# Feed-forward entry of a graph and mixture-of-experts kernel: order of the first loads, the split of W1, and TensorE's first wait

## The chip, the cores and the metric

One core of one Trainium2 chip runs the whole program. The metric is the device time of one execution in microseconds (us). The core has TensorE (PE in the rows; PEld is its weight load), VectorE (DVE), ScalarE (ACT), GpSimd (POOL) and SyncE (SP), each with an instruction queue of its own; they meet at semaphores. Here SP issues nearly all ordinary DMAs, and POOL the row gathers.

## The reference

`x` has 12500 rows of 256 columns. Two graph attention layers over 212500 edges come first, with a residual; then a feed-forward step with a residual:

```
x = x + gnn(layernorm(x), edges)                  # two attention layers
xn = layernorm(x)
logits = mean(xn over rows) @ Wr + br             # 8 experts, one choice for all rows
w = softmax ... softmax(w * scale); top 2 experts; top_w = softmax of their weights
h = gelu(xn @ W1[e] + b1[e])                      # 256 -> 512, for each chosen expert e
y = h @ W2[e] + b2[e]                             # 512 -> 256
x = x + layernorm(xn + sum over e of top_w[e] * y[e])
```

The router depends on the mean of all rows, so no expert is known before the last row of the graph part; all rows then use the same two experts.

## The kernel before

The graph part handles 106 chunks of edges in each of two layers. Its last chunks store the normalised rows (`xn_d`), the rows with their residual (`x1_d`) and the normalised rows turned by 128 columns (`xT_d`) in DRAM. The column sums stay in PSUM.

The router then runs on DVE with three exponentials on ACT. DVE writes the numbers of the two experts to `sel_i` (L1608, semaphore `r_sel`), and somewhat later the two weights, which one small matmul spreads over the partitions (L852, L1612).

The feed-forward part goes over 25 chunks of 500 rows (`NG` = 25, four blocks of 125). TensorE runs in a format that carries fewer bits than fp32, so each factor is split into a high part (a copy into that format) and a low part (the difference), and three products are added: high by high, high by low, low by high. Per chunk (`ffn_chunk` of each engine):

- ACT splits the turned inputs `fxT` into `x_hi` (`high_x`, L1058), POOL makes `x_lo` (`low_x`, L631, which sets `f_xlo`).
- TensorE makes eight hidden tiles of 128 x 500, four of each expert, with 6 matmuls each (L868), into four PSUM banks in turn.
- ACT applies Gelu with the bias `eb1` (L1066), then copies the tile to its high part (L1052); POOL subtracts for the low part `hid_lo` (L638). A Gelu waits for the low part four tiles earlier, since the Gelu outputs have four buffers.
- TensorE multiplies by W2: 64 matmuls with the high part, then 32 with the low part (`second`, L872), into four PSUM banks of 125 x 256.
- DVE adds input, bias and result, normalises and adds the residual (L1630 to L1644), and SP stores the rows.

Entry to this part, which the change touches, by engine:

- SP waits for `r_sel`, then for each expert k reads its number (L545) and issues four loads that count on one semaphore `r_load`: W1 (`eW1`, L546, 512 KB), W2 (`eW2`, L547, 512 KB), b1 (`eb1`, L549, 2 KB, one element at a time) and b2 (`eb2`, L550, spread over 125 partitions, 125 KB). Behind these it issues the turned inputs of chunks 0 and 1 (`load_turned`, L553, 500 KB each, semaphores `f_in`), then the rows of both (`load_rows`, L371 and L372).
- ACT, after the third exponential, waits for all eight loads and copies W1 of both experts to `w1_hi` in one instruction (L1046, `f_split`); only then comes `high_x` for chunk 0.
- POOL waits for that and makes `w1_lo` of both experts (L627); then `low_x` for chunk 0.
- DVE waits for all eight loads, scales W2 by the weights (L1617), casts it to `w2_hi` (L1618), makes `w2_lo` (L1619, semaphore `r_ready`) and the weighted bias `eb2s` (L1620, L1621).
- TensorE waits for `r_ready`, then in its first chunk for `f_xlo`.

In the rows a tile laid over another shows the name of the tile below it: `G` is `fxT` (buffer G0), `eW1` and `eW2` (G1), or `eb2` and the Gelu outputs (G2); `onehot` is `w1_hi` or `w2_hi`; `w_lo` is `w1_lo` or `w2_lo`.

Of the kernel before, what the change touches and what calls it, by code (L numbers as in the profile page):

```python
# [22 lines left out]
ALU = mybir.AluOpType  # L23
# [7 lines left out]
P = 128  # L31
NBLK = 125
# [11 lines left out]
TOP_K = 2  # L44
# [50 lines left out]
def build(nc, x, src, dst, W1, as1, ad1, b1, W2, as2, ad2, b2, Wr, br, fW1, fb1, fW2, fb2, gamma, beta, out):  # L95
# [39 lines left out]
    with ExitStack() as ctx:  # L135
# [3 lines left out]
        def sem(name):  # L139
            return ctx.enter_context(nc.semaphore(name))  # L140
# [200 lines left out]
            "f_hid", "f_gelu", "f_out", "f_read", "f_done", "f_hi", "f_lo", "f_split"))  # L341
        f_in = [sem(f"f_in{q}") for q in range(2)]
        f_xhi, f_xlo = sem("f_xhi"), sem("f_xlo")

        xrows = x.rearrange("(b p) d -> p b d", p=NBLK)
        outrows = out.rearrange("(b p) d -> p b d", p=NBLK)
# [31 lines left out]
        def _(sp):  # L378
# [161 lines left out]
                            sp.sem_inc(wait_here, 1)  # L540


            sp.wait_ge(r_sel, 1)
            for k in range(TOP_K):
                e = sp.value_load(sel_i[0:1, k:k + 1], min_val=0, max_val=NX - 1)  # L545
                sp.dma_start(eW1[:, k, :, :], fW1[bass.ds(e, 1), :, :].rearrange("e (t p) f -> p (e t) f", p=P)).then_inc(r_load, 16)  # L546
                sp.dma_start(eW2[:, k, :, :], fW2[bass.ds(e, 1), :, :].rearrange("e (t p) n -> p (e t) n", p=P)).then_inc(r_load, 16)  # L547
                with nc.allow_non_contiguous_dma(reason="a bias by partition"):
                    sp.dma_start(eb1[:, k, :], fb1[bass.ds(e, 1), :].rearrange("e (t p) -> p (e t)", p=P)).then_inc(r_load, 16)  # L549
                sp.dma_start(eb2[:, k, :], fb2[bass.ds(e, 1), :].rearrange("e n -> (e n)").partition_broadcast(NBLK)).then_inc(r_load, 16)  # L550

            def load_turned(g, q):
                sp.dma_start(fxT[q][:], xT_d.rearrange("t p n -> p t n")[:, :, bass.ds(g * CHUNK, CHUNK)]).then_inc(f_in[q], 16)  # L553

# [2 lines left out]
                move_rows(sp, fx1[q], x1rows[:, bass.ds(g * GRP, GRP), :], f_ok[q])  # L557
            for g in range(2):
                load_turned(g, g)
            for g in range(2):  # L560
                load_rows(g, g)

# [13 lines left out]
        @block.gpsimd  # L576
        def _(pool):
            ch = Chain(pool, None)
            nc.gpsimd.memset(ident[:], 0.0).then_inc(s_const, 1)
            nc.gpsimd.memset(hself[2][:], 0.0).then_inc(s_zero, 1)  # L580
            nc.gpsimd.iota(node_iota[:], [[1, P]], base=0, channel_multiplier=0, allow_small_or_imprecise_dtypes=True).then_inc(s_const, 1)
            nc.gpsimd.iota(block_base[:], [[NBLK, NB]], base=0, channel_multiplier=0, allow_small_or_imprecise_dtypes=True).then_inc(s_const, 1)
            nc.gpsimd.iota(row_iota[:], [[0, 1]], base=0, channel_multiplier=1, allow_small_or_imprecise_dtypes=True).then_inc(s_const, 1)
            nc.gpsimd.iota(rt[:, 1, :], [[1, NX]], base=0, channel_multiplier=0, allow_small_or_imprecise_dtypes=True).then_inc(s_const, 1)
            pool.wait_ge(s_const, 5)
            nc.gpsimd.affine_select(out=ident[:], in_=ident[:], compare_op=ALU.not_equal, fill=1.0, base=0,
                                    pattern=[[-1, P]], channel_multiplier=1).then_inc(s_const, 1)

            pool.wait_ge(s_starts, 1)
            fit = pool.value_load(fits_i[0:1, 0:1], min_val=0, max_val=1)  # L590
            with pool.If(fit > 0):
                for l in range(2):
                    s = L[l]
                    if l == 0:
                        pool.wait_ge(tab_st[0], 16 * NT)
                        pool.wait_ge(tab_st[1], 16 * NT)
                    else:
                        for q in range(2):
                            pool.wait_ge(L[0]["stored"][q], 16 * (NC // 2) + 16)

                    def gather(b, half, q, third, r, s=s, l=l):
                        pool.wait_ge(s["src_ok"][q], half * 16 + 16)
                        if not isinstance(b, int) or b >= 3:
                            pool.wait_ge(s["main_done"], b - 2)
                        elif l == 1:
                            pool.wait_ge(L[0]["main_done"], NC)
                        pool.sem_inc(wait_here, 1)
                        for t in range(T):
                            pool.indirect_dma_start(out=G[r][:, t, 0:HWX], out_offset=None, in_=tables[l],  # L609
                                                    in_offset=bass.IndirectOffsetOnAxis(ap=src_w[q][:, t:t + 1], axis=0)).then_inc(s["gathered"][r], 16)  # L610
                    ch.steps(NC, 3, 1, gather, unroll=6)
            with pool.Else():
                for l in range(2):
                    with pool.Fori(0, NB) as b:
                        with pool.Fori(0, NW) as w:
                            pool.wait_ge(g_edges, (b * NW + w) * 32 + (l * NB * NW * 32 + 32))
                            pool.sem_inc(wait_here, 1)
                            for t in range(TG):
                                pool.indirect_dma_start(out=G[0][0:ER, t, 0:HWX], out_offset=None, in_=tables[l],
                                                        in_offset=bass.IndirectOffsetOnAxis(ap=src_w[0][0:ER, t:t + 1], axis=0)).then_inc(g_gathered, 16)  # L620
                            pool.wait_ge(g_gathered, 16 * TG)
                            pool.sem_inc(g_rows_ok, 1)
                            pool.inc_swdge_sem([g_gathered], [16 * TG], mode="sub")


            pool.wait_ge(f_split, 1)
            nc.gpsimd.tensor_tensor(w1_lo, eW1, w1_hi, ALU.subtract).then_inc(f_split, 1)  # L627

            def low_x(g, q):
                pool.wait_ge(f_xhi, g + 1)  # L630
                nc.gpsimd.tensor_tensor(x_lo, fxT[q], x_hi, ALU.subtract).then_inc(f_xlo, 1)  # L631

            def ffn_low(g, half, q):
                for n in range(NH):
                    if n == NH - 1 and not (isinstance(g, int) and g == NG - 1):
                        low_x(g + 1, 1 - q)
                    pool.wait_ge(f_hi, g * NH + (n + 1))
                    nc.gpsimd.tensor_tensor(hid_lo[:, n, :], gelu_out[:, n % 4, :], hid_hi[:, n, :], ALU.subtract).then_inc(f_lo, 1)  # L638
            low_x(0, 0)
            ch.steps(NG, 2, 3, ffn_low)  # L640
# [3 lines left out]
        def _(pe):  # L644
# [207 lines left out]
            pe.matmul(p_small[:, 16:16 + TOP_K], ones[:, :], wsel[:, :], start=True, stop=True).then_inc(r_wb, 1)  # L852


            pe.wait_ge(r_ready, 1)
            hbank = [p_st[0], p_st[1], p_expand, p_rows]
            obank = [p_acc[0], p_xt, p_h, p_acc[1]]

            def ffn_chunk(g, half, q):
                pe.wait_ge(f_xlo, g + 1)  # L860
                for n in range(NH):
                    c = g * NH + n
                    if not (isinstance(c, int) and c < 4):
                        pe.wait_ge(f_gelu, c - 3)
                    k, f = n // FT, slice((n % FT) * P, (n % FT + 1) * P)
                    for t in range(KT):
                        for i, (w, v) in enumerate(((w1_hi, x_hi), (w1_hi, x_lo), (w1_lo, x_hi))):
                            m = pe.matmul(hbank[n % 4][:, 0:CHUNK], w[:, k, t, f], v[:, t, :], start=(t == 0 and i == 0), stop=(t == KT - 1 and i == 2))  # L868
                    m.then_inc(f_hid, 1)

                def second(j, n, h, w, first=False, last=False):
                    return pe.matmul(obank[j][0:NBLK, 0:D], h[:, n, j * NBLK:(j + 1) * NBLK], w[:, n // FT, n % FT, :], start=first, stop=last)  # L872
                for j in range(GRP):
                    if not (isinstance(g, int) and g == 0):
                        pe.wait_ge(f_read, g * GRP + (j + 1 - GRP))
                    for n in range(NH - 1):
                        if j == 0:
                            pe.wait_ge(f_hi, g * NH + (n + 1))
                        second(j, n, hid_hi, w2_hi, first=(n == 0))
                        second(j, n, hid_hi, w2_lo)  # L880
# [14 lines left out]
        def _(act):  # L895
# [146 lines left out]
            for arg, done in ((r_arg, r_exp), (r_arg2, r_exp2), (r_arg3, r_exp3)):  # L1042
                act.wait_ge(arg, 1)
                nc.scalar.activation(rt[:, 4, :], rt[:, 3, :], ACT.Exp).then_inc(done, 1)
            act.wait_ge(r_load, 16 * 4 * TOP_K)
            nc.scalar.copy(w1_hi, eW1).then_inc(f_split, 1)  # L1046
            hbank = [p_st[0], p_st[1], p_expand, p_rows]

            def high(g, n):
# [10 lines left out]
            def ffn_chunk(g, half, q):  # L1060
# [12 lines left out]
                if not (isinstance(g, int) and g == NG - 1):  # L1073
                    high_x(g + 1, half + q, 1 - q)
            high_x(0, 0, 0)
            ch.steps(NG, 2, 3, ffn_chunk)


        @block.vector
        def _(dve):  # L1080
# [530 lines left out]
            dve.wait_ge(r_wb, 1)  # L1611
            link(vec.tensor_copy(wsel_b[:], p_small[:, 16:16 + TOP_K]))  # L1612

            dve.wait_ge(r_load, 16 * 4 * TOP_K)
            for k in range(TOP_K):
                w = eW2[:, k, :, :].rearrange("p t n -> p (t n)")
                link(vec.tensor_scalar(w, w, wsel_b[:, k:k + 1], None, ALU.mult))  # L1617
# [50 lines left out]
```

## Time and profile before

| | us |
|---|---|
| median of 3 runs | 5109.86 (5109.5 to 5111.76) |
| profiled execution, its own time | 5103.44 |
| span of the profile | 5101.6 |
| chosen experts known (start of the read of their numbers) | 4498.17 |
| first feed-forward matmul | 4523.91 |

Times in the rows are microseconds from the start of the span. The span is one execution, and 1.84 us of the execution's own time lie outside it. A share of busy time over the whole span says little here, as the graph part takes almost nine tenths of it; the entry is read from views limited to it. "Idle before" is the time an engine stood before an instruction, with what released it.

### The profile page before, as it was taken

How to read it: one execution, taken by the hardware profiler on the slowest of the kernel's cores; microseconds unless marked ns; L12 is line 12 of the kernel's file. 1: busy time of each engine (PE TensorE's matmuls, PEld its weight loads, DVE VectorE, ACT ScalarE, POOL GpSimd, SP SyncE). 2: the span in 40 equal slices, each digit the busy share in tenths (PEclk: the TensorE clock that was granted, in tenths of full speed). 3: DMA queues.
4: the chain of work that ended last, by engine and by line, in shares of the span. 5: the costliest groups of instructions: out<-in, count | busy, mean ns of one | idle time of the engine just before them, and what ended most of it. 6: DMA issues, size and time to landing. Idle time of an engine off the chain costs nothing.

```text
span 5101.6 us, 105364 instructions
## 1 busy us (share of the span) xinstructions
PE 3826.4 (75%) x27129; PEld 3022.3 (59%) x27129; DVE 4048.2 (79%) x19221; ACT 1593.6 (31%) x3181; POOL 3550.1 (70%) x3629
## 2 busy tenths in 40 slices
PE   7677777777777777775777777777777777769998
PEld 6455555555555555554555555555555555559997
DVE  8577777777777777776888888888888888868898
ACT  4333333333333333332222232232222222234443
POOL 0577777777777777766777777777777777735554
PEclk9788888888888887886777777777777777779999
DMA  7444444444444444444555555555555555523333
GB/s 215 121 123 122 124 122 122 123 122 122 124 122 122 124 122 123 122 113 107 141 140 142 143 140 143 142 139 145 139 140 144 140 140 145 136 71 97 92 85 85
DMA packets 403748, 648.60 MB, mean 127 GB/s; under 512 B 133826, under 2 KB 288946, under 8 KB 403377
## 3 DMA queue, kind: packets, MB, share of 16 engines
q0 software_dynamic: 162816, 458.71, 35.0%
q1 hardware_dynamic: 240597, 186.89, 13.0%
q14 instruction: 303, 2.48, 0.2%
q8 instruction: 32, 0.52, 0.0%
HBM read 562.02 MB, written 84.24 MB: 127 GB/s over the span
## 4 chain that ended last, share of the span: by engine, by line
POOL 46%; issue 25%; DVE 19%; PE 4%; DMA 3%; ACT 1%; DVEq 1%; SPq 0%; POOLq 0%; ACTq 0%
POOL G L609 45%; PE p_acc L786 2%; DMA G<-table,src_w 2%; DVE rs L365 1%; DVE rs L363 1%; DVE rs L366 1%; DVE G L1435 1%; DVE stats L1635 1%; DVE xg L1633 1%; ACT hs L981 1%; DVE x L1303 1%; DVE rs L1217 1%; DVE xg L1640 1%; DMA G<-in_x 1%; DVE xg L1642 1%
## 5 line engine op out<-in xcount | busy, mean ns | idle before, releaser
L609 POOL DMA_INDIRECT G<-table,src_w x3392 | 3229.9, 952 | 1223.8 <-issue 1174.2
L786 PE MATMUL p_acc<-G,onehot 128*128 128x265 f32 x6784 | 2191.6, 485 | 118.7 <-DVE G L1435 107.7
L786 PEld LDWEIGHTS p_acc<-G,onehot 128*128 128x128 f32 x6784 | 1602.3, 245 | 496.1 <-DVE G L1435 113.5
L1435 DVE TENSOR_TENSOR G<-G,p_h 128x512 f32<-128x512 f32 x1696 | 1086.2, 677 | 16.4 <-DVE x L1303 10.3
L1233 DVE TENSOR_SCALAR onehot_b<-node_iota_b,dloc 128x128 bf16<-128x128 bf16 x3392 | 741.2, 260 | 0.1
L713 PE MATMUL p_st<-ident_b,onehot_b 128*128 128x128 bf16 x3392 | 303.1, 241 | 516.8 <-DVE onehot_b L1233 516.8
L964 ACT COPY hT<-p_xt 128x256 f32<-128x256 f32 x212 | 79.0, 372 | 1884.6 <-PE p_xt L737 1884.6
L713 PEld LDWEIGHTS p_st<-ident_b,onehot_b 128*128 128x128 bf16 x3392 | 221.0, 107 | 623.8 <-issue 319.9
L940 ACT COPY onehotT<-p_st 128x1024 bf16<-128x1024 bf16 x424 | 426.9, 1007 | 371.7 <-PE p_st L713 368.9
L724 PE MATMUL p_expand<-parts_q,onehotT 128*128 128x8 bf16 x10176 | 337.7, 168 | 206.4 <-ACT onehotT L940 206.4
L724 PEld LDWEIGHTS p_expand<-parts_q,onehotT 128*128 128x128 bf16 x10176 | 311.5, 103 | 235.4 <-ACT onehotT L940 224.8
L1329 DVE COPY vF<-G 128x64 f32<-128x64 f32 x212 | 47.9, 226 | 473.9 <-DMA G<-table,src_w 424.9
L638 POOL TENSOR_TENSOR hid_lo<-G,hid_hi 128x500 fp32r<-128x500 f32 x200 | 253.8, 1272 | 239.4 <-ACT hid_hi L1052 229.9
L949 ACT CAST onehot<-onehot_b 128x2048 fp32r<-128x2048 bf16 x212 | 400.1, 1887 | 0.0
L753 PE MATMUL p_rows<-ident,rF 128*4 128x128 f32 x212 | 59.3, 280 | 338.2 <-DVEq L1344 337.9
L753 PEld LDWEIGHTS p_rows<-ident,rF 128*4 128x4 f32 x212 | 17.5, 82 | 422.6 <-DVEq L1344 422.5
L973 ACT COPY hout<-p_h 128x264 f32<-128x264 f32 x106 | 40.2, 379 | 723.8 <-PE p_h L746 723.8
L981 ACT ACTIVATE hs<-hself,self_s 128x64 f32<-128x64 f32 x848 | 225.6, 336 | 33.0 <-ACT self_s L977 20.0
L1266 DVE TENSOR_SCALAR self_s<-p_acc 128x1 f32<-128x1 f32 x212 | 32.9, 155 | 195.1 <-PE p_acc L786 195.1
L1066 ACT ACTIVATE G<-p_st,eb 128x500 f32<-128x500 f32 x100 | 68.0, 680 | 283.2 <-PE p_st L868 283.1
L1286 DVE TENSOR_TENSOR num<-hs,p_acc 128x256 f32<-128x256 f32 x212 | 89.2, 421 | 80.7 <-ACT hs L981 80.7
L1325 DVE TENSOR_TENSOR_SCAN rF<-penF,vF 128x68 f32<-128x68 f32 x424 | 123.0, 290 | 0.1
(256 smaller groups left out, 6387.5 us busy)
## 6 DMA issues: line engine op xcount, KB each, us to landing
G<-table,src_w POOLq DMA_INDIRECT x3392
hself<-table SPq DMA_DIRECT2D x212, 132.0 KB, 2.6
table<-hout SPq DMA_DIRECT2D x106, 132.0 KB, 2.8
x_d<-x SPq DMA_DIRECT2D x106, 128.0 KB
xn_d<-xn SPq DMA_DIRECT2D x106, 128.0 KB
xT_d<-hT SPq DMA_DIRECT2D x106, 128.0 KB, 3.8
xres<-in_x SPq DMA_DIRECT2D x105, 128.0 KB, 2.8
G<-xT_d SPq DMA_DIRECT2D x25, 500.0 KB, 6.5
```

What stands on the lines that cost most here:

```text
L609: pool.indirect_dma_start(out=G[r][:, t, 0:HWX], out_offset=None, in_=tables[l], in_offset=bass.IndirectOffsetOnAxis(ap=src_w[q][:, t:t + ...
L638: nc.gpsimd.tensor_tensor(hid_lo[:, n, :], gelu_out[:, n % 4, :], hid_hi[:, n, :], ALU.subtract).then_inc(f_lo, 1)
L713: m = pe.transpose(bankt[:, (t - lo) * P:(t - lo + 1) * P], onehot_b[q][:, t, :], ident_b[:])
L724: m = pe.matmul(p_expand[:, t * 8:t * 8 + 8], onehotT[:, t, :], parts_q[q][:, k, :], start=(k == 0), stop=(k == 2))
L786: m = pe.matmul(p_acc[q][:, 0:GW], onehot[q][:, t, :], G[r][:, t, :], start=(t == 0), stop=(t == T - 1))
L940: nc.scalar.copy(onehotT[:, lo:hi, :], p_stb[(gi + q * (NGROUPS_ST % 2)) % 2][:, 0:(hi - lo) * P].rearrange("p (t n) -> p t n", n=P)).then ...
L949: nc.scalar.copy(onehot_r[q][:], onehot_b[q][:]).then_inc(s["wide_ok"], 1)
L981: m = nc.scalar.activation(hs[:, h * C:(h + 1) * C], hself[r][:, h * C:(h + 1) * C], ACT.Copy, scale=self_s[:, 3, h:h + 1])
L1233: m = vec.tensor_scalar(onehot_b[q][:, t, :], node_iota_b[:, :], dloc[:, t:t + 1], None, ALU.is_equal)
L1286: c1 = ch.do(vec.tensor_tensor(num[:], hs[:], acc[:, 0:D], ALU.add))
L1325: vec.tensor_tensor_scan(flat(rF), flat(penF[q]), flat(vF), -BIG, ALU.add, ALU.max)
L1435: vec.tensor_tensor(hv, hv, p_weight[:, t0:t1, :].unsqueeze(3).to_broadcast([P, 2, HEADS, C]), ALU.mult).then_inc(s["prod_ok"], 1)
```

## The change

SP issues `load_turned` for chunks 0 and 1 ahead of its wait for `r_sel`. After the wait it loads for each expert W1 and b1 only, both counting on a semaphore of that expert (`w1_in`); W2 and b2 of both experts follow, on `r_load`, and then the rows. ACT does `high_x` for chunk 0 first, and then copies W1 expert by expert as each arrives (`w1_hi_ok`). The low part of W1 is made by DVE, expert by expert (`w1_lo_ok`), ahead of its work on W2; POOL no longer does it. TensorE waits for the two parts of an expert's W1 ahead of the first tile that uses them, in chunk 0 only, and for `r_ready` ahead of the products with W2 of chunk 0.

```diff
 # SP
-            sp.wait_ge(r_sel, 1)
-            for k in range(TOP_K):
-                e = sp.value_load(sel_i[0:1, k:k + 1], min_val=0, max_val=NX - 1)
-                sp.dma_start(eW1[:, k, :, :], ...).then_inc(r_load, 16)
-                sp.dma_start(eW2[:, k, :, :], ...).then_inc(r_load, 16)
-                sp.dma_start(eb1[:, k, :], ...).then_inc(r_load, 16)
-                sp.dma_start(eb2[:, k, :], ...).then_inc(r_load, 16)
             for g in range(2):
                 load_turned(g, g)
+            sp.wait_ge(r_sel, 1)
+            expert = []
+            for k in range(TOP_K):
+                e = sp.value_load(sel_i[0:1, k:k + 1], min_val=0, max_val=NX - 1)
+                expert.append(e)
+                sp.dma_start(eW1[:, k, :, :], ...).then_inc(w1_in[k], 16)
+                sp.dma_start(eb1[:, k, :], ...).then_inc(w1_in[k], 16)
+            for k, e in enumerate(expert):
+                sp.dma_start(eW2[:, k, :, :], ...).then_inc(r_load, 16)
+                sp.dma_start(eb2[:, k, :], ...).then_inc(r_load, 16)
             for g in range(2):
                 load_rows(g, g)
 # POOL
-            pool.wait_ge(f_split, 1)
-            nc.gpsimd.tensor_tensor(w1_lo, eW1, w1_hi, ALU.subtract).then_inc(f_split, 1)
 # PE
-            pe.wait_ge(r_ready, 1)
             ...
                     c = g * NH + n
+                    if isinstance(c, int) and c < NH and c % FT == 0:
+                        pe.wait_ge(w1_hi_ok[c // FT], 1)
+                        pe.wait_ge(w1_lo_ok[c // FT], 1)
             ...
+                if isinstance(g, int) and g == 0:
+                    pe.wait_ge(r_ready, 1)
                 for j in range(GRP):
 # ACT
-            act.wait_ge(r_load, 16 * 4 * TOP_K)
-            nc.scalar.copy(w1_hi, eW1).then_inc(f_split, 1)
             ...
             high_x(0, 0, 0)
+            for k in range(TOP_K):
+                act.wait_ge(w1_in[k], 32)
+                nc.scalar.copy(w1_hi[:, k], eW1[:, k]).then_inc(w1_hi_ok[k], 1)
             ch.steps(NG, 2, 3, ffn_chunk)
 # DVE
-            dve.wait_ge(r_load, 16 * 4 * TOP_K)
+            for k in range(TOP_K):
+                dve.wait_ge(w1_hi_ok[k], 1)
+                vec.tensor_tensor(w1_lo[:, k], eW1[:, k], w1_hi[:, k], ALU.subtract).then_inc(w1_lo_ok[k], 1)
+            dve.wait_ge(r_load, 16 * 2 * TOP_K)
```

## Rows read from the trace of the kernel before

**Rows 1.** The page's chain of work that ended last: shares of the span by engine.
```profile
POOL 46%; issue 25%; DVE 19%; PE 4%; DMA 3%; ACT 1%; DVEq 1%; SPq 0%; POOLq 0%; ACTq 0%
```
**Rows 2.** The same chain in order of time, at the entry: start us, us, what.
```profile
4498.17 0.28 SPq L545
...
4504.71 7.50 DMA G<-in_L_ffn_b
4512.24 1.91 ACT onehot L1046
4514.22 5.25 POOL w_lo L627
4519.47 4.31 POOL x_lo L631
4523.91 5.34 PE p_st L868 x12
```
**Rows 3.** Timeline of SP's queue at the entry: start us, us, engine, line, operation.
```profile
4498.92 0.41 SPq L546 DMA_DIRECT2D G<-in_L_ffn_W  x1
...
4501.89 0.39 SPq L546 DMA_DIRECT2D G<-in_L_ffn_W  x1
...
4505.48 2.45 SPq L553 DMA_DIRECT2D G<-xT_d  x2
```
**Rows 4.** Waits of SP's queue, 4480 to 4530: total us, times, longest.
```profile
SPq L545 <- DVE sel_i L1608: 6.9, 1, 6.9
```
**Rows 5.** Line L553, all 25 loads of turned inputs: from issue to landing.
```profile
DMA to landing us min/median/max: 3.8/6.5/10.7
```
**Rows 6.** Two half-microsecond windows while weights load; last columns: PEclk, DMA share, GB/s.
```profile
4502.00:4502.50 0.50, 0.00 (x0) 0.00 (x0) 0.00 (x0) 0.00 (x0) 0.00 (x0) 0.50 1.08 389
...
4504.50:4505.00 0.50, 0.00 (x0) 0.00 (x0) 0.00 (x0) 0.00 (x0) 0.00 (x0) 0.50 0.69 100
```
**Rows 7.** Timeline of DVE at the entry; in brackets: idle before, and releaser.
```profile
4512.32 1.54 DVE L1617 TENSOR_SCALAR G<-G,wsel_b 128x1024 f32<-128x1024 f32 x2 [11.97 <-DMA G<-in_L_ffn_b]
4513.89 1.23 DVE L1618 CAST onehot<-G 128x2048 fp32r<-128x2048 f32 x1
4515.15 6.47 DVE L1619 TENSOR_TENSOR w_lo<-G,onehot 128x2048 fp32r<-128x2048 f32 x1
4521.55 2.38 DVE L1620 TENSOR_SCALAR eb2s<-G,wsel_b 125x256 f32<-125x256 f32 x1
...
4524.47 1.23 DVE L1630 TENSOR_TENSOR xg<-xng,eb2s 125x1024 f32<-125x1024 f32 x1
```
**Rows 8.** Timeline of POOL in the first chunk.
```profile
4530.54 1.27 POOL L638 TENSOR_TENSOR hid_lo<-G,hid_hi 128x500 fp32r<-128x500 f32 x1 [6.78 <-ACT hid_hi L1052]
4532.23 8.04 POOL L638 TENSOR_TENSOR hid_lo<-G,hid_hi 128x500 fp32r<-128x500 f32 x6 [0.41 <-ACT hid_hi L1052]
4540.44 2.34 POOL L631 TENSOR_TENSOR x_lo<-G,x_hi 128x1000 fp32r<-128x1000 f32 x1 [0.17 <-ACT x_hi L1058]
4542.73 1.26 POOL L638 TENSOR_TENSOR hid_lo<-G,hid_hi 128x500 fp32r<-128x500 f32 x1
```
**Rows 9.** Timeline of ACT at the entry.
```profile
4498.50 0.21 ACT L1044 ACTIVATE rt<-rt 1x8 f32<-1x8 f32 x1 [3.79 <-DVE rt L1583]
...
4514.42 1.03 ACT L1058 CAST x_hi<-G 128x1000 fp32r<-128x1000 f32 x1 [0.28 <-DMA G<-xT_d]
4515.46 1.28 ACT L1066 ACT_TABLE_LOAD   x1
```
**Rows 10.** Timeline of PE, chunk 0: first and last high-part matmul with W2 (64).
```profile
4537.54 0.28 PE L872 MATMUL p_acc<-onehot,hid_hi 128*125 128x256 f32 x1
...
4544.97 0.28 PE L872 MATMUL p_acc<-onehot,hid_hi 128*125 128x256 f32 x1
```
**Rows 11.** Windows of chunk 0 and the next: length, busy PE, PEld, DVE, ACT, POOL, PEclk, DMA, GB/s.
```profile
4523.80:4546.00 22.20, 22.09 (x119) 19.60 (x120) 1.83 (x3) 10.36 (x17) 12.44 (x9) 0.86 0.08 24
4546.00:4568.30 22.30, 22.30 (x146) 20.41 (x145) 19.92 (x33) 10.35 (x17) 12.64 (x9) 1.00 0.00 1
```

More of the change, by code:

```diff
@@ L343, in build @@
         f_xhi, f_xlo = sem("f_xhi"), sem("f_xlo")
+        w1_in, w1_hi_ok, w1_lo_ok = ([sem(f"{n}{k}") for k in range(TOP_K)] for n in ("w1_in", "w1_hi_ok", "w1_lo_ok"))
         xrows = x.rearrange("(b p) d -> p b d", p=NBLK)
@@ L540, in _ @@
                             sp.sem_inc(wait_here, 1)
-            sp.wait_ge(r_sel, 1)
-            for k in range(TOP_K):
-                e = sp.value_load(sel_i[0:1, k:k + 1], min_val=0, max_val=NX - 1)
[L546 to L550, printed above, removed]
             def load_turned(g, q):
@@ L559, in _ @@
                 load_turned(g, g)
+            sp.wait_ge(r_sel, 1)
[3 more added lines that the diff above has]
+                expert.append(e)
+                sp.dma_start(eW1[:, k, :, :], fW1[bass.ds(e, 1), :, :].rearrange("e (t p) f -> p (e t) f", p=P)).then_inc(w1_in[k], 16)
+                with nc.allow_non_contiguous_dma(reason="a bias by partition"):
+                    sp.dma_start(eb1[:, k, :], fb1[bass.ds(e, 1), :].rearrange("e (t p) -> p (e t)", p=P)).then_inc(w1_in[k], 16)
+            for k, e in enumerate(expert):
+                sp.dma_start(eW2[:, k, :, :], fW2[bass.ds(e, 1), :, :].rearrange("e (t p) n -> p (e t) n", p=P)).then_inc(r_load, 16)
+                sp.dma_start(eb2[:, k, :], fb2[bass.ds(e, 1), :].rearrange("e n -> (e n)").partition_broadcast(NBLK)).then_inc(r_load, 16)
             for g in range(2):
```

## The prediction

> **What bounds the kernel now.** First the chain that ended last, by engine: it belongs mostly to the row gathers of GpSimd (POOL), with DVE next [rows 1]. That is the graph part, which ends near 4488 us of the span and which the change does not touch. So I read the same chain in order of time from there on [rows 2]. Between the choice of the experts (4498.2) and the first feed-forward matmul (4523.9) it names no PE work: SyncE (SP) issues eight weight loads, the last lands at 4512.2, ScalarE (ACT) splits both experts' W1 (1.91), POOL makes W1's low half (5.25) and then the low half of the first inputs (4.31). TensorE stands idle for all of it. The reader should see a serial hand-over, every link waiting for a whole step that covers both experts.
>
> Behind the entry comes the loop of 25 chunks. Its windows show PE busy for 22.30 us of 22.30 and DVE for 19.92 [rows 11]: the loop goes at TensorE's pace. So whatever TensorE starts earlier moves the end by as much, unless something stops it within its first chunk.
>
> **The order of issue.** SP stands waiting for the experts for 6.9 us, from 4491.3 on [rows 4]; only then come the weights, and the input loads behind them, from 4505.5 [rows 3].
>
> **Two engines that stop each other.** On DVE the low half of W2 took 6.47 us, and the 256-column instruction after it 2.38 [rows 7]. The 1024-column sum behind them, with POOL idle, took 1.23, so 2048 columns should cost about 2.2 (my estimate, allowing for the fixed part). The ends explain it: POOL's W1 low half ends at 4519.47 [rows 2], and 2.15 us later, at 4521.62, DVE's instruction ends; then POOL's inputs end at 4523.78, and DVE's short one at 4523.93. Whole instructions took turns. POOL's same 1000-column step takes 2.34 alone [rows 8] and 4.3 here. I use this below: a DVE and a POOL operation do not overlap.
>
> **The change part by part.**
>
> *Input loads ahead of the router (SP).* Two issues move from 4505.5 into SP's 6.9 us of waiting [rows 3, 4], which hides them; nothing else is queued behind them there. These loads land 3.8 to 10.7 us after issue, 6.5 in the median [rows 5]: by 4498, at worst 4502. ACT's third exponential, after which their split now comes, ends at 4498.7; with 1.03 for the split [rows 9] and 2.34 for POOL [rows 8] the inputs are ready at 4502.2, at worst 4505.5. If that cover went, the first matmul would wait for it, as it does today.
>
> *W1 and b1 of an expert by themselves.* W1 of the first expert is asked for at the same moment as before, 4498.92 [rows 3], its b1 in the next slot. The trace has no landing for it. Nearest is the 500 KB input load: 6.5 gives 4505.4. Bounds: the shortest such load, 3.8, gives 4502.7; the landing of all eight [rows 2] gives 4512.2. b1 comes in 4-byte pieces, and while such pieces ran the queues were 0.69 busy at 100 GB/s, against 1.08 at 389 [rows 6]; this is why I do not take the lower end. I take 4505.4 for both.
>
> In the Trainium skill, "DMA: Bandwidth & Descriptors" (the table of the two cost components) prices a transfer at about 2.0 us fixed plus its bytes at 436 GB/s, so 3.2 us for 512 KB, landing at 4502.1 as an estimate. By it the sum below would be about 3 us better; the rows here show no load of that size under 3.8 us.
>
> *The split, expert by expert.* ACT: half of 1.91, so 1.0 [rows 2], to 4506.4. DVE: 1024 columns, 1.23 by the sum of that size [rows 7], POOL being idle by then, to 4507.7. The 5.25 on POOL is gone. With hand-overs TensorE begins at **4507.8** against 4523.9: 16.1 earlier; by the bounds 18.8 or 9.3.
>
> *Second expert.* Its W1 went at 4501.89 [rows 3] with two issues ahead of it that are now later, so about 4500.9; plus 6.5, plus the same split, 4509.8. TensorE needs it after four of eight hidden tiles, more than half of 13.6 us after its start [rows 10]: cost nothing. ACT does this split and the 1.28 table load [rows 9] before the first Gelu: done about 4509.8, while the first hidden tile takes TensorE till about 4510.5. If the second W1 landed as late as 4512.2, ACT would be free at 4514.5, still ahead of the fifth tile.
>
> *W2 and b2 last, and TensorE's wait for them moved behind the first 48 matmuls.* The same eight loads with the same first issue: I leave the last landing at 4512.2 (less load traffic behind it could only help). DVE then scales W2 (1.54), casts it (1.23) and makes its low half (2.15): 4517.3 with POOL idle. TensorE asks for it 13.6 us after its start [rows 10], at 4521.4. So 4 us of slack, of which the turns with POOL take about 1.3. Keeping both expert numbers in registers of SP adds no instruction that waits; I price it at nothing, under 0.1 us.
>
> *What the early start gives back.* Today DVE finishes its preparation before POOL's first hidden low half at 4530.54, 6.6 us after TensorE's start [rows 8]. Now that one falls at 4514.4, in the midst of DVE's work. What DVE does after that moment holds POOL up: the tail of the cast 0.7, W2's low half 2.15, the two bias instructions about 0.7 (freed of their waits), and the first chunk's sum 1.23: 4.8 us. POOL has 0.4 of idle there, and its eight low halves otherwise run back to back [rows 8], the last ending at 4543.99. TensorE's high matmuls run from 4537.54 to about 4545.2 and the last low half is wanted at 4546.0 [rows 10], so 2.0 us of slack. Late by 4.4 against 2.0: TensorE stands **2.3 us**. From below: no loss, if DVE's instructions fall between POOL's; from above: 4.8.
>
> **Sum.** 16.1 - 2.3 = 13.8 us. The profiled execution took 5103.44, so 5089.6 in its own terms. The median of the runs shown is 6.4 us above it (5109.86); the same subtraction gives **5096.1**.
>
> **The rivals.**
>
> *The first weights come no earlier.* All loads share the queues, and the second expert's and W2's pieces may take bandwidth from the first. Then the start is 4514.6; DVE's work lies ahead of POOL's again, so nothing is given back: 9.3, giving 5100.6. For it: the queues are full all through [rows 6]. Against it: W1 is asked for first, and traffic at 389 GB/s moves 512 KB in 1.4 us.
>
> *Turns and clock.* TensorE stands longer than 2.3 in its first chunk and the granted clock falls back. Before the entry it is 0.50 (1.2 GHz) [rows 6], in the first chunk 0.86, in the loop 1.00 [rows 11]. The second half of a chunk lasts about 11 us [rows 10]; at half speed most of that is paid again. A loss of some 10 in place of 2.3 leaves 6: 5104. Against: one short stand need not bring the clock down.
>
> *Slower.* DVE's low margin in the loop is the mechanism: 19.92 busy of 22.30, plus gaps between its instructions [rows 11]. If the first chunk leaves DVE in another step against POOL, so that each chunk has one more collision of a whole 1.27 us low half [rows 8], 24 chunks cost 30 us and the change 16: 5126. It decides from 0.6 us a chunk upward (13.8 over 24). Against it: DVE starts each chunk on TensorE's results, as now, so the relation to POOL, which also follows TensorE, should be the same.
>
> *It doesn't do what it says.* If the split still ended with the inputs' low half on POOL (inputs landing late), the start would be at most some 2 us later than above; this lies within the range.
>
> **How the numbers follow.** Forecast with its bounds 0.80; weights no earlier 0.08; turns and clock 0.08; slower 0.04. 0.2% is 10.2 us, about what a measurement of this kernel can tell from no change. The forecast is beyond it; of the first rival (9.3, on the edge) I count half and of the second a quarter: faster 0.86, same 0.10, slower 0.04. The range: the bound of 18.8 without any loss is 5091.1; the first rival with half a microsecond is 5101. Outside lie the slower case, most of the clock case, and a rest: 2 in 10 at most.
>
> **What would show it.** Right: input loads issued near 4491 on SP; POOL's input low half about 2.3 long, ending before the first W1 low half on DVE; first matmul near 4508; W2's low half on DVE stretched or POOL's low halves stretched; loop windows still 22.3 with PE full; a gap of 0 to 5 us on PE in chunk 0. Wrong: a first matmul after 4511; a wait for W2 on PE; a loop longer than 22.3 a chunk. The forecast would be too low in gain if the first W1 landed under 4 us after issue.

## The result and the profile after

| | before | changed |
|---|---|---|
| median | 5109.5 us (7 runs, 5108.19 to 5114.62) | 5093.02 us (7 runs, 5082.18 to 5095.74) |
| profiled execution | 5103.44 | 5082.18 |
| span | 5101.6 | 5080.4 |
| expert numbers written (DVE), into the span | 4497.99 | 4491.31 |
| from there to the end of the span | 603.6 | 589.1 |

The ratio is 0.9963, 95% interval 0.9951 to 0.9974: faster by 0.26 to 0.49%. Against the median shown ahead of the prediction (5109.86), 0.9963 is 5090.95, a hair below the lower bound that the prediction works out (5091.1); the changed kernel's own median lies inside. The direction was as forecast, the size just beyond the edge of the range. The ratio's interval, in the same terms, is a gain of 13 to 25 us.

The two spans differ by 21.2 us, more than the medians. The table's fourth line says why: the graph part, the same code in both, was 6.7 us shorter in the second profile. So I read everything below from the write of the expert numbers on. By that the change is worth 603.6 - 589.1 = 14.5 us here. Below, "to the end" always means the time from the write of the expert numbers to the end of the span.

The chain that ended last, changed kernel, in order of time (start us, us, what), answers to [rows 2]:

```profile
4492.23 0.38 SPq L557
...
4497.09 9.34 DMA G<-in_L_ffn_b
4506.45 0.85 DVE G L1625
4507.32 1.65 DVE G L1625
4509.00 2.19 DVE onehot L1626
4511.21 3.25 DVE w_lo L1627
4514.51 3.35 PE p_acc L874 x14
```

W1's split and POOL are gone from this stretch. What holds the end now is the landing of the last b2, three DVE steps on W2, and then TensorE's products with W2. TensorE's timeline for the same stretch:

```profile
4498.84 0.76 PE L870 MATMUL p_st<-x_hi,onehot 128*128 128x500 f32 x1 [5.37 <-DVE w_lo L1621]
...
4511.93 0.38 PE L870 MATMUL p_rows<-x_hi,w_lo 128*128 128x500 f32 x1
4514.51 0.58 PE L874 MATMUL p_acc<-onehot,hid_hi 128*125 128x256 f32 x1 [2.20 <-DVE w_lo L1627]
4514.89 0.41 PE L874 MATMUL p_acc<-w_lo,hid_hi 128*125 128x256 f32 x1
```

The first matmul comes 7.5 us after the expert numbers (4498.84 less 4491.31); before it was 25.9 [rows 2]. Then a stand of 2.20 us ahead of the products with W2, released by W2's low half, and slow matmuls behind it. The engines that feed it, ACT, then POOL, then DVE, in their timelines:

```profile
4491.93 1.01 ACT L1060 CAST x_hi<-G 128x1000 fp32r<-128x1000 f32 x1
4496.31 1.05 ACT L1080 CAST onehot<-G 128x1024 fp32r<-128x1024 f32 x1 [3.38 <-DMA eb<-in_L_ffn_b]
```

```profile
4493.02 2.29 POOL L631 TENSOR_TENSOR x_lo<-G,x_hi 128x1000 fp32r<-128x1000 f32 x1 [44.34 <-ACT x_hi L1060]
4505.47 12.76 POOL L638 TENSOR_TENSOR hid_lo<-G,hid_hi 128x500 fp32r<-128x500 f32 x7 [10.16 <-ACT hid_hi L1054]
```

```profile
4497.47 1.23 DVE L1621 TENSOR_TENSOR w_lo<-G,onehot 128x1024 fp32r<-128x1024 f32 x1 [3.80 <-ACT onehot L1080]
4501.19 1.23 DVE L1621 TENSOR_TENSOR w_lo<-G,onehot 128x1024 fp32r<-128x1024 f32 x1 [2.50 <-ACT onehot L1080]
4506.45 2.51 DVE L1625 TENSOR_SCALAR G<-G,wsel_b 128x1024 f32<-128x1024 f32 x2 [4.03 <-DMA G<-in_L_ffn_b]
4509.00 2.18 DVE L1626 CAST onehot<-G 128x2048 fp32r<-128x2048 f32 x1
4511.21 3.25 DVE L1627 TENSOR_TENSOR w_lo<-G,onehot 128x2048 fp32r<-128x2048 f32 x1
```

The inputs are split before the first W1 is there; the inputs' low half takes 2.29 instead of 4.33. DVE's three steps on W2 take 2.51, 2.18 and 3.25, where [rows 7] has 1.54 and 1.23 for the first two; POOL's seven low halves fill 12.76 us, against 1.27 and 8.04 with 0.41 between [rows 8]. On these steps the two engines take turns. The windows (columns as in [rows 11]) show the stand, the stretch behind it, and the second chunk:

```profile
4512.30:4514.50 2.20, 0.01 (x1) 0.00 (x0) 2.20 (x2) 2.10 (x4) 2.20 (x2) 0.96 0.38 114
4514.50:4517.60 3.10, 3.09 (x14) 3.09 (x15) 3.03 (x3) 0.51 (x1) 3.10 (x3) 0.50 0.07 25
...
4527.40:4549.70 22.30, 22.30 (x146) 20.41 (x145) 20.94 (x30) 10.35 (x17) 12.65 (x9) 1.00 0.01 4
```

During the stand the granted clock is 0.96; behind it, it is 0.50 (1.2 GHz) for 3.1 us, in which 14 matmuls ran. The loop is as before, PE full.

### The profile page after: what moved, and what is told of

Read it like the earlier page. It is cut to its first block, busy times and chain, and to the rows that moved or that the text cites. A ratio compares the mean times of both kernels' runs of the same rounds, so it can differ in the third digit from the quotient of the medians.

```text
span 5080.4 us, 105368 instructions
## 1 busy us (share of the span) xinstructions
PE 3831.8 (75%) x27129; PEld 3026.8 (60%) x27129; DVE 4050.7 (80%) x19223; ACT 1593.3 (31%) x3182; POOL 3539.1 (70%) x3628
## 3 DMA queue, kind: packets, MB, share of 16 engines
q1 hardware_dynamic: 240597, 186.89, 12.9%
## 4 chain that ended last, share of the span: by engine, by line
POOL 42%; issue 26%; DVE 21%; PE 6%; DMA 3%; ACT 1%; DVEq 1%; SPq 0%; POOLq 0%; ACTq 0%
POOL G L612 42%; PE p_acc L786 3%; DMA G<-table,src_w 2%; DVE rs L367 2%; DVE G L1440 1%; DVE rs L365 1%; ACT hs L985 1%; DVE x L1308 1%; DVE rs L1222 1%; DVE onehot_b L1238 1%; DVE stats L1643 1%; DVE xg L1641 1%; PE p_st L713 1%; DVE rs L364 1%; DVE xg L1648 1%
```

## The experiments

**Theory E**: the entry makes all of the gain, and the graph part's difference is spread between executions. **Rival G**: the change moves the graph part too. Both kernels were run again unchanged, five times beside the kernel before.

e1, the kernel before against itself (no edit):

> The kernel before against itself. I split each profile at the write of the expert numbers: before 4497.99 us of graph part and 603.6 us from there to the end; after 4491.31 and 589.1. Theory E (the entry alone): the 6.7 us by which the graph parts differ are spread between executions; so here the second part is 603.6 within 1 us again, the graph part may differ by some us from 4497.99, and the ratio is 1.000 within 0.1%. Rival G (the change also moves the graph part): the graph part here is within 1 us of 4498, and only kernels with the change show 4491.

e2, the changed kernel again (no edit):

> The changed kernel once more. Theory E: 589.1 us within 1 us from the expert numbers to the end, the graph part scattered like that of the kernel before, and a gain of 14.5 us, ratio 0.9972 within 0.001. Rival G: the graph part again near 4491 and a gain of about 21 us, ratio 0.9959.

The measured ratios are 0.9998 (0.9989 to 1.0007) for e1 and 0.9970 (0.9958 to 0.9983) for e2; rival G's 0.9959 still lies inside the second interval, so the ratio alone does not decide. The write of the expert numbers does. DVE's timeline of e1 and then of e2:

```profile
4493.85 0.16 DVE L1608 CAST sel_i<-rt 1x2 int32<-1x2 f32 x1
```

```profile
4496.20 0.15 DVE L1613 CAST sel_i<-rt 1x2 int32<-1x2 f32 x1
```

The unchanged kernel came 4.1 us earlier than in its first profile, the changed one 4.9 later than in its first. Over the twelve profiles of this study the moment lies between 4491.3 and 4501.8, with no order by kernel: G falls. To the end, e1 took 603.85 (span 5097.7), as before within 0.3. e2 took 586.7 (span 5082.9), not 589.1 within 1 as expected; this part of the expectation missed. e2 had the same stand, but not the slow clock behind it. PE's timeline of e2 and its windows:

```profile
4503.45 0.76 PE L870 MATMUL p_st<-x_hi,onehot 128*128 128x500 f32 x1 [5.09 <-DVE w_lo L1621]
...
4518.60 0.38 PE L874 MATMUL p_acc<-onehot,hid_hi 128*125 128x256 f32 x1 [2.22 <-DVE w_lo L1627]
```

```profile
4516.40:4518.60 2.20, 0.00 (x1) 0.00 (x1) 2.20 (x2) 2.11 (x4) 2.20 (x1) 1.00 0.78 197
4518.60:4521.70 3.10, 3.10 (x26) 3.10 (x27) 3.03 (x3) 0.50 (x1) 3.10 (x3) 1.00 0.06 21
```

The clock column stays at 1.00 through the stand, and 26 matmuls run in the 3.1 us where 14 ran in the first profile. The clock makes about 1.5 of the 2.4 us between the two profiles: from the first product with W2 to the second chunk took 12.9 us in the first and 11.4 in e2. Most of the rest was gained ahead of the products, which began 23.2 and 22.4 us after the expert numbers.

e10, the changed kernel a third time (no edit):

> A third look at the changed kernel, for the clock behind TensorE's stand of 2.2 us ahead of its products with W2. The two looks so far had the same stand; in one the clock fell to half for 3.1 us (589.1 us to the end), in the other it stayed at 1.00 (586.7). If it is a matter of chance: either value, 586 to 590, with the stand again 2.0 to 2.5 and the difference explained by the clock alone. If the stand itself varies: another length of the stand.

It took 589.6 us to the end. Its PE timeline and its windows:

```profile
4504.33 0.76 PE L870 MATMUL p_st<-x_hi,onehot 128*128 128x500 f32 x1 [5.30 <-DVE w_lo L1621]
...
4520.67 0.38 PE L874 MATMUL p_acc<-onehot,hid_hi 128*125 128x256 f32 x1 [3.54 <-DVE w_lo L1627]
```

```profile
4520.60:4521.60 1.00, 0.93 (x7) 0.93 (x8) 1.00 (x2) 0.00 (x0) 1.00 (x1) 1.00 0.07 26
...
4522.60:4523.60 1.00, 1.00 (x6) 1.00 (x6) 0.96 (x2) 0.00 (x0) 1.00 (x2) 0.50 0.00 0
```

Here the stand was 3.54 us, so the stand varies too: DVE's scaling took 3.28 instead of 2.51. The clock fell in this one as well, but only a microsecond after the matmuls had started again. The three profiles give a gain of 14.1 to 17.0 us in the entry, against the mean of 603.7 for the kernel before.

**Which part of the change earns it?** Four kernels show this, with one profile each (two of the first).

e4 and e5, the kernel before with the inputs' half alone:

```diff
 # SP: load_turned(0, 0), load_turned(1, 1) ahead of sp.wait_ge(r_sel, 1)
 # ACT
-            act.wait_ge(r_load, 16 * 4 * TOP_K)
-            nc.scalar.copy(w1_hi, eW1).then_inc(f_split, 1)
             ...
             high_x(0, 0, 0)
+            act.wait_ge(r_load, 16 * 4 * TOP_K)
+            nc.scalar.copy(w1_hi, eW1).then_inc(f_split, 1)
 # POOL: low_x(0, 0) ahead of w1_lo
 # PE
             pe.wait_ge(r_ready, 1)
+            pe.wait_ge(f_split, 2)
```

> Kernel before with the inputs' half alone: turned inputs of chunks 0 and 1 asked for ahead of the router, split on ACT and POOL before W1; weights still in one piece, W1's low half for both experts on POOL, TensorE waits for all at its head. If the early inputs are worth only the step that stood last on POOL (4.3 us with its turn): first matmul near 23.7 us after the expert numbers instead of 25.9, limited by W1's low half on POOL and W2's on DVE taking turns, 2.2 us gained: 601.4. Rival (the traffic of the inputs delayed the weights before): the weights also land earlier than 14.3 us after the expert numbers, and the gain is over 3.5 us.

> The inputs' half alone once more. In its first run the weights landed 16.9 us after the expert numbers (14.3 and 14.6 in the kernel before) and the gain was nothing: 603.8 us to the end. If that was a stray landing (the second b1 took 2.8 us to issue, 0.6 and 1.6 in the kernel before): landing near 14.5 again, first matmul near 24, 601.5 to the end. If loading the inputs first makes the weights land later: 16.5 to 17 again and 603.8.

They took 603.8 and 602.8 us to the end, a gain of nothing and of 0.9 us. The weights landed at 16.9 and 16.1 us after the expert numbers instead of 14.3 and 14.6 (read at the start of the DVE step that waits for them), in both profiles with a second b1 that took over 2.7 us to issue. While it was being issued the DMA engines ran low: 54 GB/s at a share of 0.39 in e4's microsecond from 4500, and 62 at 0.20 in e5's from 4501. So e4's expectation missed on both sides, and e5 came near its second branch (16.5 to 17, 603.8), not its first: the later landing is no stray, and the delay shows at the issue of the second b1 rather than in full DMA engines. Why that issue takes longer in this order stays open. DVE's and PE's timelines of e5:

```profile
4511.17 1.54 DVE L1617 TENSOR_SCALAR G<-G,wsel_b 128x1024 f32<-128x1024 f32 x2 [13.72 <-DMA G<-in_L_ffn_b]
...
4514.01 6.46 DVE L1619 TENSOR_TENSOR w_lo<-G,onehot 128x2048 fp32r<-128x2048 f32 x1
```

```profile
4520.52 0.79 PE L868 MATMUL p_st<-x_hi,onehot 128*128 128x500 f32 x1 [23.27 <-DVE w_lo L1619]
```

TensorE waits for W2's low half on DVE, which had to let POOL's W1 pass (6.46).

e7, the changed kernel with the inputs behind the weights:

```diff
-            for g in range(2):
-                load_turned(g, g)
             sp.wait_ge(r_sel, 1)
             ...
+            for g in range(2):
+                load_turned(g, g)
             for g in range(2):
                 load_rows(g, g)
```

> Changed kernel with the turned inputs asked for behind the weights again, the rest as changed. ACT splits them first, so everything waits for them: landing about 16.5 us after the expert numbers as in the kernel before, inputs ready at 19.9, first W1 halves at about 19.8, first matmul near 20 instead of 7.3; DVE's work on W2 then comes behind W1's low halves, at 21 to 27. TensorE would ask for W2 at 33.6 and not stand. End: 603.6 less about 6, 597.5. If the expert-wise weights alone carried the change, it would be below 592.

It took 597.4 us to the end, as expected: 6.3 us of gain are left. ACT's and PE's timelines:

```profile
4513.37 1.02 ACT L1060 CAST x_hi<-G 128x1000 fp32r<-128x1000 f32 x1 [14.63 <-DMA G<-xT_d]
```

```profile
4518.01 0.76 PE L870 MATMUL p_st<-x_hi,onehot 128*128 128x500 f32 x1 [17.81 <-DVE w_lo L1621]
```

The parts don't add. The early inputs alone gain 0 to 1 us, with the unexplained later landing in it. The other parts without the early inputs (weights expert by expert, W1's low half on DVE, the moved wait) gain 6.3. All together gain 14 to 17. TensorE's start is the later of two branches, inputs and weights, and shortening one leaves the other.

e8, the changed kernel with the wait for `r_ready` back at TensorE's head:

```diff
+            pe.wait_ge(r_ready, 1)
             hbank = [p_st[0], p_st[1], p_expand, p_rows]
             ...
-                if isinstance(g, int) and g == 0:
-                    pe.wait_ge(r_ready, 1)
                 for j in range(GRP):
```

> Changed kernel with TensorE's wait for W2 back at its head. Weights land 14.2 to 15.1 us after the expert numbers, DVE's work on W2 is undisturbed (1.54, 1.23 and 2.2 us, since POOL's hidden low halves have not begun): first matmul 19.5 to 20.5, no stand in chunk 0, chunk 0 25.0 us long; end 597.5 to 598.5, that is 6 us gained against the kernel before and 9 to 11 of the change lost. Rival (the turns with POOL and the clock eat most of what the moved wait brings): under 5 us lost, 592 or less.

It took 598.2 us to the end, as the first theory said, though the weights landed at 15.3, a little later than expected. So 8.6 to 11.5 us of the gain hang on the moved wait, net of what the stand and the clock cost there. Its DVE timeline prices the three steps on W2 with POOL idle, 5.1 us in all:

```profile
4517.12 1.54 DVE L1624 TENSOR_SCALAR G<-G,wsel_b 128x1024 f32<-128x1024 f32 x2 [4.48 <-DMA G<-in_L_ffn_b]
4518.69 1.23 DVE L1625 CAST onehot<-G 128x2048 fp32r<-128x2048 f32 x1
4519.95 2.29 DVE L1626 TENSOR_TENSOR w_lo<-G,onehot 128x2048 fp32r<-128x2048 f32 x1
```

e6, W1's low half back on POOL:

```diff
 # POOL, behind low_x(0, 0)
+            for k in range(TOP_K):
+                pool.wait_ge(w1_hi_ok[k], 1)
+                nc.gpsimd.tensor_tensor(w1_lo[:, k], eW1[:, k], w1_hi[:, k], ALU.subtract).then_inc(w1_lo_ok[k], 1)
 # DVE: the same loop taken out
```

> Changed kernel with W1's low half back on POOL, expert by expert, behind the first inputs' low half; DVE starts with W2. Theory: nothing else runs on either at that time, so it costs only POOL's longer instruction, 2.3 against 1.23: first matmul 8.3 us after the expert numbers instead of 7.3, chunk 0 as long as in the changed kernel, end 0.5 to 1.5 us later (587.5 to 590.5). Rival: DVE being free earlier, its work on W2 begins with the landing all the same, so no gain there; if the second expert's low half on POOL meets DVE's scaling of W2, more than 2 us are lost.

It took 588.1 us to the end, within the theory's range; the first matmul came 8.4 us after the expert numbers. POOL took 2.34 and 2.38 for what DVE does in 1.23. The move to DVE is worth about 1 us of start. Its worth at the end does not show: with a shorter stand for W2 (0.56), another of 0.70 for a hidden tile, and the clock at 1.00 behind them, this kernel's end lies among those of the changed kernel.

**What makes TensorE stand?** It may be the late landing of b2 (theory L) or the turns with POOL (rival P).

e3, b2 of both experts last:

```diff
+        b2_in = sem("b2_in")
             for k, e in enumerate(expert):
                 sp.dma_start(eW2[:, k, :, :], ...).then_inc(r_load, 16)
-                sp.dma_start(eb2[:, k, :], ...).then_inc(r_load, 16)
+            for k, e in enumerate(expert):
+                sp.dma_start(eb2[:, k, :], ...).then_inc(b2_in, 16)
 # DVE
-            dve.wait_ge(r_load, 16 * 2 * TOP_K)
+            dve.wait_ge(r_load, 16 * TOP_K)
             ...
+            dve.wait_ge(b2_in, 16 * TOP_K)
             link(vec.tensor_scalar(eb2s[:], eb2[:, 0, :], ...))
```

> Changed kernel with b2 of both experts loaded after both W2, on a semaphore of its own; DVE waits for W2 alone before its work on W2 and for b2 only before the weighted bias. Theory L (TensorE's stand of 2.2 us before its products with W2 and the 1.5 us at half clock behind it come from the late landing of the last b2): W2 is there 1.5 to 2.5 us earlier, DVE's work meets less of POOL's, the stand is under 0.5 us and the clock stays at 1.00: 585.5 us within 1 from the expert numbers to the end. Rival P (it is the turns with POOL that cost, whenever W2 lands): W2's low half is still stretched to over 3 us, the stand stays over 1.5, and the end moves by less than 1 us: 588.5 or more.

It took 585.8 us to the end; the ratio is 0.9963 (0.9949 to 0.9976). DVE's, ACT's and PE's timelines:

```profile
4511.90 1.54 DVE L1627 TENSOR_SCALAR G<-G,wsel_b 128x1024 f32<-128x1024 f32 x2 [1.47 <-DMA G<-in_L_ffn_W]
4513.48 2.18 DVE L1628 CAST onehot<-G 128x2048 fp32r<-128x2048 f32 x1
4515.69 3.24 DVE L1629 TENSOR_TENSOR w_lo<-G,onehot 128x2048 fp32r<-128x2048 f32 x1
```

```profile
4520.15 0.68 ACT L1070 ACTIVATE G<-p_expand,eb 128x500 f32<-128x500 f32 x1 [1.62 <-POOL hid_lo L640]
```

```profile
4521.38 0.38 PE L876 MATMUL p_acc<-onehot,hid_hi 128*125 128x256 f32 x1 [0.17 <-ACT hid_hi L1056]
...
4522.65 0.38 PE L876 MATMUL p_acc<-onehot,hid_hi 128*125 128x256 f32 x1 [0.78 <-ACT hid_hi L1056]
```

W2 is there 12.1 us after the expert numbers instead of 14.2 to 15.1, the wait for it is gone, and the clock stays at 1.00 behind it, as theory L said. But the turns are not gone (3.24 and 2.18 again): now POOL's low halves are late, a Gelu waits 1.62 for one, and TensorE stands 0.95 in two pieces. So P's mechanism is real and shows as a smaller stand elsewhere. This is the loss the prediction had in mind.

e9, on top of e3, b1 of both experts behind both W1:

```diff
-                    sp.dma_start(eb1[:, k, :], ...).then_inc(w1_in[k], 16)
+                for k, e in enumerate(expert):
+                    sp.dma_start(eb1[:, k, :], ...).then_inc(b1_in, 16)
 # ACT
-                act.wait_ge(w1_in[k], 32)
+                act.wait_ge(w1_in[k], 16)
             ...
+            act.wait_ge(b1_in, 16 * TOP_K)
             ch.steps(NG, 2, 3, ffn_chunk)
```

> The kernel with b2 last, and b1 of both experts behind both W1 on a semaphore that only ACT's first Gelu needs; a split waits for its W1 alone. Theory: b1's 4-byte pieces hold up the first W1's completion by about 0.7 us and the second's by more: first matmul 6.2 to 6.8 us after the expert numbers instead of 7.24, but W2 lands as in the kernel with b2 last (12 us) and the products with W2 wait for DVE's turns with POOL, so the end is within 1 us of 585.8. Rival: the early start is kept whole, 584.8 or less.

ACT's timeline:

```profile
4502.20 1.04 ACT L1083 CAST onehot<-G 128x1024 fp32r<-128x1024 f32 x1 [3.10 <-DMA G<-in_L_ffn_W]
4504.01 1.05 ACT L1083 CAST onehot<-G 128x1024 fp32r<-128x1024 f32 x1 [0.76 <-DMA G<-in_L_ffn_W]
```

The first W1 came no earlier without its b1 (first matmul 7.26): the expected 0.7 us was wrong. The second W1 came 1.7 us earlier and nobody was waiting for it. The kernel took 586.1 us to the end, within 1 us of e3, as expected; the ratio is 0.9958 (0.9944 to 0.9971). Here W2 was there at 12.7, DVE's scaling met POOL (2.44 instead of 1.54), and TensorE stood 0.54 for W2's low half and 0.70 for a hidden tile: an early landing shortens the stand, and one turn more brings a part of it back. e3 and e9 both end ahead of the changed kernel's three profiles, by 0.6 to 3.9 us; the ratios overlap and do not separate them from it.

## Why the prediction was right or wrong

**TensorE's start (16.1 us earlier, bounds 9.3 and 18.8): mis-sized.** It was 18.4 to 19.0 earlier (25.9 and 26.2 us after the expert numbers, then 7.25 to 7.53), around the upper bound. The step that failed is the landing of the first W1: I took the 6.5 us of an input load in the loop; W1 with its b1 was there 3.8 to 4.1 us after issue, near the shortest such load [rows 5]. The reason I gave for not taking the lower end, b1's small pieces [rows 6], was the wrong one: in e9, where the second W1 is issued next and both b1 only behind it, the first one still takes 3.8. By the table of the two cost components in the Trainium skill, "DMA: Bandwidth & Descriptors", 512 KB take 3.2 us as an estimate; the runs had 3.8 at best, nearer to that estimate than to the row that I chose. For the second W1 the 6.5 was close: its split began 5.7 to 6.2 us after its issue.

**W2's slack (4 us, 1.3 of it lost to turns): failed.** The start 2.3 to 2.6 us earlier ate more than half of the slack, the weights landed up to 0.9 us later than the 14.2 I had, and the turns took 2.9 us (2.51, 2.18 and 3.25 against 1.54, 1.23 and 2.29 in e8), 3.6 in e10. I had the rule of whole instructions taking turns from the trace, and counted one turn where each of three DVE steps paid one. A wait for W2 on PE stood among my signs of being wrong, and it came. In the Trainium skill, "SBUF — State Buffer" (Who interferes with whom) says that a cast and a scaling by a scalar can hold the port pair that DVE shares with GpSimd, and that whichever comes first keeps it for the instruction; both DVE steps agree here, the cast with 2.18 against 1.23 and the scaling with 2.51 against 1.54.

**The loss in chunk 0 (2.3 us, from late low halves): wrong cause.** TensorE stood 2.2, 2.2 and 3.5 us, for W2's low half; that the first two are near 2.3 is luck (the forecast's own terms, 4.8 less 0.4 and 2.0, give 2.4). In e2 it took 7.65 us from the first product with W2 to the first with a hidden low half, as before (7.67): the low halves were in time, which I put down to the time that the stand for W2 gave POOL. The forecast cause appeared only where that stand was short or gone: 0.95 us in e3, 0.70 in e6 and e9.

**The clock**: I had it as a rival with a loss of ten; it fell in two profiles of three, for some 3 us, at a cost near 1.5. Chunk 0 became 1.6 to 4.3 us longer in all (25.0 before; 26.6 to 29.3).

**The sum (13.8 us)**: the entry gave 14.1 to 17.0. In the first profile and in e10 the two mis-sized terms cancelled in part (start better, chunk 0 worse), so that 13.8 came near by luck; in e2 both were on the better side.

**The other rivals**: "weights no earlier" fell, as the start shows. "Slower" fell: the stretch from the second chunk's first matmul to the last matmul took 535.0 us before and 535.4 after. "It doesn't do what it says" fell, since the inputs were split before the first W1 was there.

**The range** was drawn from entry terms alone, and its lower end took the start at its bound with no loss behind it. The earlier start brought the entry's gain up to 17.0, which is still inside; the rest up to the 18.9 us of the ratio is traced to no step and lies within the ratio's interval. One execution to the next, the graph part varies by some 10 us, and a gain of 14 to 17 measured over such runs reaches the edge; this belonged in the range.

## What to carry to other kernels

Where an engine's start is the later of two branches, cost the change as a whole: here the two halves alone gave at most 1 and 6.3 us, together 14 to 17. A wait moved behind work is only as good as the slack it leaves, and moving the start earlier shrinks that slack and puts new neighbours beside the work that fills it; price each of its instructions with the new neighbour running. To compare two profiles of a long program, measure from an event next to the change, not from the start of the span.

## What the runs showed of the hardware

- The same stand of 2.2 us left TensorE's granted clock at 1.00 in one execution (e2) and was followed by 3.1 us at 0.50 in another (the first profile); in a third (e10, a stand of 3.5 us) it fell only after the matmuls had started again.
- With 1 MB of inputs loaded before the router, the same eight weight loads in the same order landed 1.4 to 2.6 us later (16.1 and 16.9 us after the expert numbers against 14.3 and 14.6), with 2.7 and 2.8 us for the issue of the second b1 instead of 0.6 and 1.6. In the changed kernel, which also loads the inputs early but has the weights in another order, they landed at 14.2 to 15.1. This is not explained.
- The graph part, the same code in all twelve profiles, took between 4491 and 4502 us. Where in it the spread arises was not looked for.
